# Attention scores of two heads at a time, each contracted over its own 32 rows of the array

## The chip, the core and the metric

The kernel runs on one core of a Trainium2 chip. The metric is the device time of one execution in microseconds, the median of several runs; the profile is one further execution, recorded instruction by instruction.

## What is computed

The kernel is a decoder of 16 sequences of 128 tokens and 128 channels: a four-layer state-space block, a cross attention ("cross0"), a local attention block, a causal attention, a second cross attention ("cross1") and a quantised MLP, each followed by a residual and a layer norm. The change concerns two of them, cut to this:

```
# cross0: 8 heads of 16 channels, keys and values from a context, padded keys masked
k, v = split(ctx @ W_src.T + b_src);  q = x @ W_tgt.T + b_tgt
attn = softmax(where(mask, q_h . k_h / 4, -inf))
out  = concat([x, attn @ v_h]) @ W_out.T + b_out
# causal: 16 heads of 8 channels
q, k, v = split(x @ w_attn.T + b_attn)
attn = softmax(where(tril, q_h . k_h / sqrt(8), -1e9))
out  = (attn @ v_h) @ w_proj.T + b_proj
```

## The kernel before

The sequences are worked on in four quads of four (`QB = 4`, so `QT` = 512 tokens), one `run` of `attention_phase` for each, with a barrier between them. Queries `qT` and keys `kT` are held transposed: 128 channels on the partitions, 512 tokens along them. A score of one head must contract over that head's channels alone (16 or 8 of the 128). The kernel gets this by masked copies of the keys: `split(h)` (line 1166, VectorE) multiplies `kT` by a column of `head_rows`, which is 1 on the rows of head h and 0 elsewhere, into `kz[:, h]`. The matmul of head h then contracts all 128 rows of `qT` with `kz[:, h]`.

A quad's `run` has two parts. Ahead of the loop: transpose of the tokens, projections to keys (line 1053), queries (1056) and values (1060), their evictions by ScalarE and VectorE, four `split`s, and the values' bias (1177) and, in cross0, their mask (1181). TensorE starts on scores when the values are evicted. Then the loop over heads (8 or 16), on four engines that run beside each other and wait by semaphore:

- TensorE, `att_tensor`: `scores(h)` is the mask (line 684, one bf16 matmul of 512 columns) and for each of the four sequences one f32 matmul of 128 columns (line 686), which the chip runs as two weight loads and two matmuls, so eight of each. `transposed(h)` is four transposes of the probabilities (line 695), `weighted(h)` four f32 matmuls with the values (line 707, 9 or 17 columns, again eight instructions of each kind). The order is scores(0), scores(1), and then for each h: scores(h+2), transposed(h), weighted(h-1). Three banks (0, 1, 6) hold scores.
- VectorE, `att_vector`: for each h, `split(h+4)`, in heads 1 and 3 a part of the last quad's layer norm, the row maxima (line 766), the subtraction (line 776), and once `G` heads (4 in cross0, 8 in causal) are weighted, `finish`: reciprocal (755) and multiply (757). `finish` waits for the value matmuls of its G heads with everything behind it on VectorE queued; it is called after the subtraction of head G+1.
- ScalarE, `att_scalar`: exponential of head h (734), then the copy of the transposed probabilities of head h-1 (729).
- GpSimd only takes part in the layer norm (lines 112, 114).

At the end, line 1075 transposes the result and the next run begins with the output projection (line 944). `local_phase` and cross1 use the same `att_tensor`, without the change.

Of the kernel before, what the change touches and what calls it, by code (L numbers as in the profile page):

```python
# [15 lines left out]
P = 128  # L16
NB = 16
T = 128
C = 128
BANK = 512  # L20
QB = 4
QT = QB * T
# [647 lines left out]
ATT_SEMS = "scores_done scores_used probs_ready pt_done pt_used pv_done o_used".split()  # L670


def att_tensor(pe, q, ps, a, H, dh, G, mask, score_banks=(0, 1, 6), others=None, before_scores=None, before_values=None):

    NS = len(score_banks)

    def scores(h):
        bank = ps[:, score_banks[h % NS], :]
        if before_scores:
            before_scores(h)  # L680
        if h >= NS:
            pe.wait_ge(q["scores_used"], h - NS + 1)
        if mask is not None:
            pe.matmul(bank, mask[0], mask[1], start=True, stop=False)
        for b in range(QB):
            ins = pe.matmul(bank[:, b * T:(b + 1) * T], a["qT"][:, h * dh // P, b * T:(b + 1) * T],  # L686
                            a["kz"][:, h, b * T:(b + 1) * T], start=(mask is None and b == 0), stop=(b == QB - 1))
        ins.then_inc(q["scores_done"], 1)

    def transposed(h):  # L690
        pe.wait_ge(q["probs_ready"], h + 1)
        if h >= 2:
            pe.wait_ge(q["pt_used"], h - 1)
        for b in range(QB):
            ins = pe.transpose(ps[:, PT_BANKS[h % 2], b * T:(b + 1) * T], a["prob"][:, h % NPR, b, 0:T], a["ident"][:, :])
        ins.then_inc(q["pt_done"], 1)

    def weighted(h):
        g, slot = h % G, (h // G) % 2
        pe.wait_ge(q["pt_used"], h + 1)  # L700
        if before_values:
            before_values(h)
        if g == 0 and h // G >= 2:
            pe.wait_ge(q["o_used"], h // G - 1)
        bank = ps[:, O_BANKS[slot], 0:QB * G * (dh + 1)].rearrange("p (b g d) -> p b g d", b=QB, g=G)
        for b in range(QB):
            ins = pe.matmul(bank[:, b, g, :], a["pT"][:, h % 2, b * T:(b + 1) * T], a["vo"][:, b, h, :],
                            start=(g == 0 and b == 0), stop=(g == G - 1 and b == QB - 1))
        ins.then_inc(q["pv_done"], 1)

    for h in range(NS - 1):
        scores(h)
    for h in range(H):
        if others:
            others(h)
        if h + NS - 1 < H:
            scores(h + NS - 1)
        transposed(h)
        if h >= 1:
            weighted(h - 1)  # L720
    weighted(H - 1)
# [60 lines left out]
        done += 1  # L782


def att_buffers(s, H, dh, G, width=T):
    return dict(
        qT=s.sb("qT", [P, H * dh // P, QT]), kz=s.sb("kz", [P, H, QT]), vo=s.sb("vo", [P, QB, H, dh + 1]),
        prob=s.sb("prob", [P, NPR, QB, width]), pT=s.sb("pT", [P, 2, QT]), mx=s.sb("mx", [P, 2, QB]),
        rec=s.sb("rec", [P, QB, G]), osb=s.sb("osb", [P, QB, H * dh]), oT=s.sb("oT", [P, H * dh // P, QT]),
    )  # L790


def attention_phase(nc, k, d, kind):
# [3 lines left out]
    H, dh, G = dict(cross0=(8, 16, 4), causal=(16, 8, 8), cross1=(16, 64, 1))[kind]  # L797
# [5 lines left out]
    width = T + (kind == "cross1")  # L803
# [3 lines left out]
    with ExitStack() as ctx:  # L807
        s = Scope(nc, ctx, kind)
        W, rows = d["weights"].W, d["weights"].rows
        a = att_buffers(s, H, dh, G, width)  # L810
        a["ident"] = ident
        xq = s.sb("xq", [P, QB, C])
        xT = s.sb("xT", [P, QT])
# [6 lines left out]
        null = None  # L820
# [4 lines left out]
        if kind == "cross1":  # L825
# [4 lines left out]
            null = dict(scores=s.sb("nullsc", [P, QB, H]), part=s.sb("nullpart", [P, 2, QB, dh + 1]))  # L830
# [3 lines left out]
        q = {n: s.sem(n) for n in names}  # L834
        ps = s.banks()
# [77 lines left out]
        def run(quad, now, before, more=False):  # L913
# [7 lines left out]
            with nc.Block(no_gpsimd_drain=True) as block:  # L921
# [112 lines left out]
                else:  # L1034
                    @block.tensor
                    def _(pe):
                        ar, dr = a_ring(), d_ring()
                        if before:
                            project_out(pe, dr.fill(pe)).then_inc(q["d_done"], 1)
                        if not now:  # L1040
                            return
                        pe.wait_ge(q["xq_ready"], 1)
                        bank = ar.fill(pe)
                        for b in range(QB):
                            ins = pe.transpose(bank[:, b * T:(b + 1) * T], xq[:, b, :], ident[:, :])
                        ins.then_inc(q["a_done"], 1)
                        keys = lambda kc: ctq[:, kc, :] if KC == 2 else xT[:, :]
                        if kind == "causal":
                            pe.wait_ge(q["a_used"], 1)
                        kring = dr if kind == "cross0" else ar  # L1050
                        bank = kring.fill(pe)
                        for kc in range(KC):
                            ins = pe.matmul(bank, wk[:, kc, :], keys(kc), start=(kc == 0), stop=(kc == KC - 1))
                        ins.then_inc(kring.done, 1)
                        pe.wait_ge(q["a_used"], 1)
                        pe.matmul(kring.fill(pe), wq, xT[:, :], start=True, stop=True).then_inc(kring.done, 1)
                        bank = dr.fill(pe)
                        for b in range(QB):
                            for kc in range(KC):
                                ins = pe.matmul(bank[:, b * C:(b + 1) * C], keys(kc)[:, b * T:(b + 1) * T], wv[:, kc, :], start=(kc == 0), stop=(kc == KC - 1))  # L1060
                        ins.then_inc(q["d_done"], 1)
                        ar.drained(pe)
                        dr.drained(pe)
                        if kind == "cross0":
                            mask = (k["masks"][:, 2 * P:3 * P], mneg[:, :])
                            pe.wait_ge(q["mneg_ready"], 1)
                        else:
                            mask = (k["identb"][:, :], bc(k["masks"][:, 0:P].unsqueeze(1), [P, QB, P]))

                        att_tensor(pe, q, ps, a, H, dh, G, mask, before_scores=lambda h: pe.wait_ge(q["kz_ready"], h + 1))  # L1070
                        pe.wait_ge(q["o_used"], H // G)
                        pe.wait_ge(q["pt_used"], H)
                        bank = ar.fill(pe)
                        for b in range(QB):
                            ins = pe.transpose(bank[:, b * T:(b + 1) * T], a["osb"][:, b, :], ident[:, :])
                        ins.then_inc(q["a_done"], 1)
# [31 lines left out]
                def _(dve):  # L1108
                    ch = Chain(dve, q["dve_step"])
# [54 lines left out]
                    if kind != "cross1":  # L1164
                        def split(h):
                            dve.tensor_scalar(a["kz"][:, h, :], kT[:, :], head(h), None, ALU.mult).then_inc(q["kz_ready"], 1)
# [2 lines left out]
                            dve.wait_ge(q["d_used"], kT_at)  # L1169
                        else:  # L1170
                            dve.wait_ge(q["a_used"], 2)
                        for h in range(4):
                            split(h)
                        bank = dr.take(dve).rearrange("p (b h d) -> p b h d", b=QB, h=H)
                        bv = bc(rows[:, 0, :].rearrange("p (h d) -> p h d", h=H).unsqueeze(1), [P, QB, H, dh])
                        vo = a["vo"][:, :, :, 0:dh]
                        ins = dve.tensor_tensor(vo, bank, bv, ALU.add)
                        if kind == "cross0":
                            ch.link(ins)
                            mc = mcol[:, bass.ds(quad * QB, QB)].unsqueeze(2).unsqueeze(3)  # L1180
                            ins = dve.tensor_tensor(vo, vo, bc(mc, [P, QB, H, dh]), ALU.mult)
                        ins.then_inc(q["d_used"], 1)

                    def others(h):
                        if kind != "cross1" and h + 4 < H:
                            split(h + 4)
                        if before:
                            finish_before(h)

                    att_vector(dve, ch, q, ps, a, H, dh, G, null, (0, 1) if null else (0, 1, 6), others)  # L1190
            s.barrier()

        run(0, True, False, KC == 2)
# [760 lines left out]
        quantised_mlp_phase(nc, k, mlp, out)  # L1954


def head_rows(H, dh):

    return (np.arange(P)[:, None] // dh == np.arange(H)[None, :]).astype(np.float32)


def chunked(a):

    return a.reshape(-1, P, a.shape[1]).transpose(1, 0, 2).reshape(P, -1)


def layouts(i):

    f = np.float32
    d = {}  # L1970
# [13 lines left out]
    def chunks(a):  # L1984
# [17 lines left out]
    d["mask_t"] = i["mask_BxS2_fk1"].T  # L2002
    d["mask_r"] = i["mask_BxS2_fk1"].reshape(-1)
    ws, bs = i["L0_xattn_W_src"].T, i["L0_xattn_b_src"]
    d["c0_w"] = np.concatenate([i["L0_xattn_W_tgt"].T, chunked(ws[:, :C]), chunked(ws[:, C:]), chunked(i["L0_xattn_W_out"].T),
                                i["L0_xattn_b_tgt"][:, None], bs[:C, None], head_rows(8, 16)], 1)
    d["c0_rows"] = np.stack([bs[C:], i["L0_xattn_b_out"]])
    wa, ba = i["L1_attn_w_attn"].T, i["L1_attn_b_attn"]
    d["ca_w"] = np.concatenate([wa, i["L1_attn_w_proj"].T, ba[:C, None], ba[C:2 * C, None], head_rows(16, 8)], 1)
    d["ca_rows"] = np.stack([ba[2 * C:], i["L1_attn_b_proj"]])  # L2010
    wkv = i["L1_xattn_Wkv"]
    d["c1_w"] = np.concatenate([i["L1_xattn_Wq"], chunked(wkv[:, :1024]), chunked(wkv[:, 1024:]), chunked(i["L1_xattn_Wout"])], 1)
    d["c1_rows"] = np.stack([i["L1_xattn_ln_scale"], i["L1_xattn_ln_bias"]])
# [43 lines left out]
```

## Time and profile before

| what | value |
|---|---|
| median of three runs | 3000.7 us (2992.92 to 3004.63) |
| profiled execution | 3001.13 us, span 2999.3 us |
| granted TensorE clock, mean of the span | 0.835 |
| cross0, its four loops over heads | lie between 1194.6 and 1326.6 us |
| causal, its four loops over heads | lie between 2035.3 and 2235.9 us |
| first causal loop, mask of head 0 to transpose of the result | 2035.28 to 2074.73 us |
| third cross0 loop, likewise | 1266.34 to 1289.97 us |

The span is what the profile covers, from the first to the last instruction; the profiled execution's own time is 1.8 us more. Busy times of the engines overlap, so they do not add up to the span.

### The profile page before, as it was taken

To read this page: it belongs to the slowest core of one execution; us is meant where nothing else is said; L and a number is where in the kernel's file an instruction comes from. 1 tells how busy PE (TensorE), PEld (TensorE's weight loads), DVE (VectorE), ACT (ScalarE), POOL (GpSimd) and SP (SyncE) were. 2 spreads that over 40 slices of the span, in tenths; PEclk is the share of its full clock that TensorE was granted. 3 is DMA by queue.
4 is the path that set the end of the run, shared out by engine and by line. 5 is a ranking of instruction groups with operands and counts; after the bars stand their busy time and mean duration, and the time that the engine had idled before them with its cause. 6 is when DMAs were issued, how large, how long until landed. Compare 5 with 4: busy or idle time off the path is not lost. (4 is left out here: it accounts for less than half of the span.)

```text
span 2999.3 us, 31220 instructions
## 1 busy us (share of the span) xinstructions
PE 2130.1 (71%) x9713; PEld 1344.4 (45%) x9726; DVE 2021.3 (67%) x3518; ACT 1312.0 (44%) x2070; POOL 1382.6 (46%) x1243
## 2 busy tenths in 40 slices
PE   4777777766777773866777577768979999944552
PEld 1322222222322322764555255557876677633441
DVE  4888788888888896656666466656654445645467
ACT  4555555455555540223444244423434334523663
POOL 3999899989989994004444444410001111110001
PEclk8888887888888887878988788888889999955895
DMA  3334333333433431000000000001000000000000
GB/s 118 127 128 140 116 127 119 120 130 127 140 123 127 127 127 36 21 13 14 1 0 0 24 0 0 0 0 45 0 1 15 1 8 7 1 0 0 1 1 14
DMA packets 43643, 157.44 MB, mean 52 GB/s; under 512 B 3456, under 2 KB 5248, under 8 KB 43008
## 3 DMA queue, kind: packets, MB, share of 16 engines
q1 hardware_dynamic: 43520, 156.07, 15.8%
q8 instruction: 44, 0.72, 0.1%
q14 instruction: 79, 0.65, 0.1%
HBM read 153.96 MB, written 2.10 MB: 52 GB/s over the span
## 5 line engine op out<-in xcount | busy, mean ns | idle before, releaser
L565 PE MATMUL m_ps<-m_hc,ident 128*128 128x512 f32 x1024 | 606.9, 709 | 286.9 <-POOL m_hc L518 253.9
L518 POOL TENSOR_TENSOR m_hc<-m_h,m_rows 128x512 f32<-128x512 f32 x512 | 656.8, 1304 | 49.2 <-DVE m_h L466 49.1
L565 PEld LDWEIGHTS m_ps<-m_hc,ident 128*128 128x128 f32 x1024 | 199.8, 217 | 646.2 <-POOL m_hc L518 484.1
L508 POOL TENSOR_TENSOR m_dBu<-m_dtu,m_rows 128x512 f32<-128x512 f32 x256 | 331.1, 1294 | 32.1 <-issue 23.0
L466 DVE TENSOR_TENSOR_SCAN m_h<-m_ps,m_dBu 128x512 f32<-128x512 f32 x256 | 310.5, 1213 | 42.2 <-ACT m_ps L534 37.9
L466 DVE TENSOR_TENSOR_SCAN m_h<-m_dA,m_ps 128x512 f32<-128x512 f32 x256 | 306.3, 1196 | 1.0
L534 ACT ACTIVATE m_ps<-m_dt,m_A 128x508 f32<-128x508 f32 x256 | 174.9, 683 | 154.1 <-DVE m_h L466 153.6
L534 ACT ACTIVATE m_dA<-m_dt,m_A 128x508 f32<-128x508 f32 x256 | 182.3, 714 | 95.1 <-DVE m_h L466 80.0
L1630 PE MATMUL q_ps<-q_junk,q_bits 128*128 128x256 bf16 x800 | 121.7, 313 | 119.2 <-DVE q_junk L1665 119.2
L459 DVE TENSOR_TENSOR m_ps<-m_ps,m_rows 128x512 f32<-128x512 f32 x256 | 178.2, 696 | 24.7 <-issue 8.3
L1099 POOL TENSOR_TENSOR cross_nullpart<-cross_prob,cross_nv 128x260 f32<-128x260 f32 x64 | 40.3, 629 | 306.8 <-DVE cross_osb L757 175.3
L1492 POOL TENSOR_TENSOR f_turned<-f_raw,f_tab 128x256 f32<-128x256 f32 x64 | 48.0, 750 | 275.2 <-ACT f_raw L1458 275.2
L766 DVE TENSOR_REDUCE cross_mx<-cross_ps 128x4 f32<-128x512 f32 x96 | 65.8, 686 | 126.3 <-PE cross_ps L686 126.3
L1630 PEld LDWEIGHTS q_ps<-q_junk,q_bits 128*128 128x128 bf16 x800 | 81.6, 109 | 140.3 <-DVE q_junk L1665 125.0
L734 ACT ACTIVATE cross_prob<-cross_prob 128x516 f32<-128x516 f32 (+1 forms) x96 | 60.7, 632 | 184.6 <-DVE cross_prob L776 184.6
L1725 POOL PARTITION_ALL_REDUCE q_most<-q_step x2 | 0.7, 368 | 301.5 <-DVE q_step L1707 301.5
L1498 POOL TENSOR_TENSOR f_rn<-f_rn,neghalf 128x8 f32<-128x8 f32 x64 | 118.5, 1852 | 5.3
L276 PE MATMUL m_ps<-m_hT,m_convw 128*128 128x512 f32 x256 | 120.3, 593 | 0.0
L1412 PE MATMUL f_ps<-ident,f_raw 128*128 128x128 f32 x256 | 47.5, 315 | 96.4 <-DVE f_raw L1536 96.4
L686 PE MATMUL cross_ps<-cross_kz,cross_qT 128*128 128x128 f32 x768 | 105.4, 282 | 12.3 <-issue 9.1
L686 PEld LDWEIGHTS cross_ps<-cross_kz,cross_qT 128*128 128x128 f32 x768 | 101.9, 197 | 24.5 <-issue 16.5
L1670 DVE TENSOR_REDUCE q_total<-q_ps 128x1 f32<-128x256 f32 x64 | 27.1, 424 | 109.3 <-PE q_ps L1632 109.3
(342 smaller groups left out, 4811.1 us busy)
## 6 DMA issues: line engine op xcount, KB each, us to landing
m_rows<-m_rows_dram SPq DMA_DIRECT2D x128, 1024.0 KB, 5.3
cross_ctq<-in_ctx SPq DMA_DIRECT2D x8, 512.0 KB, 4.1
f_W<-in_f_w SPq DMA_DIRECT2D x2, 1604.0 KB, 6.3
w_W<-in_c_w SPq DMA_DIRECT2D x1, 3072.0 KB, 9.8
m_taps<-in_mamba_taps SPq DMA_DIRECT2D x4, 512.0 KB, 7.0
m_Wp<-in_mamba_w SPq DMA_DIRECT2D x4, 443.0 KB, 6.3
X<-in_x SPq DMA_DIRECT2D x1, 1024.0 KB, 4.8
m_rows_dram<-m_v SPq DMA_DIRECT2D x16, 64.0 KB, 1.6
```

The costliest lines, as they stand in the source:

```text
L276: ins = pe.matmul(held[0], convw[:, c, tap, :], hT[:, :, tap:tap + T], start=(tap == 0), stop=(tap == 3))
L459: dve.tensor_tensor(term_of(g), ps[:, DTU0_BANK, :], row_of(g, 0), ALU.mult).then_inc(q["dbu0_done"], 1)
L466: dve.tensor_tensor_scan(h[:, g % H_SLOTS, :], decay_of(g), term_of(g), 0.0, ALU.mult, ALU.add).then_inc(q["scan_done"], 1)
L508: pool.tensor_tensor(term_of(g), dtu1[:, f % 2, :], row_of(g, 0), ALU.mult).then_inc(q["dbu1_done"], 1)
L518: pool.tensor_tensor(hc[:, g % 6, :], h[:, g % H_SLOTS, :], row_of(g, 1), ALU.mult).then_inc(q["hc_done"], 1)
L534: act.activation(tokens(decay_of(g))[:, :, 1:T], tokens(dt[:, f % 2, g % MC, :])[:, :, 1:T], ACT.Exp, scale=A[:, g % MC, i // MC:i // MC + ...
L565: pe.matmul(ps[:, g % MC, :], ident[:, :], hc[:, g % 6, :], start=(i < MC), stop=(i >= NK - MC)).then_inc(q["acc_done"], 1)
L686: ins = pe.matmul(bank[:, b * T:(b + 1) * T], a["qT"][:, h * dh // P, b * T:(b + 1) * T], a["kz"][:, h, b * T:(b + 1) * T], start=(mask is ...
L734: act.activation(pr, pr, ACT.Exp, scale=scale).then_inc(q["probs_ready"], 1)
L766: chain.link(dve.tensor_reduce(mx, s, AX.X, ALU.max))
L1498: pool.tensor_tensor(rn[:, i % 3, :], rn[:, i % 3, :], neghalf[:, 0:H], ALU.pow).then_inc(q["rn_ready"], 1)
L1630: pe.matmul(ranks, ones["bit"][:, :], flags[:, c * W:(c + 1) * W], start=(c == 0), stop=False)
```

## The change

The scores of cross0 and causal are made for two heads at once (`scores_of_two`), each head's matmul over 32 partitions only. Head s of the original order becomes number `s % 4 * (H/4) + s // 4` in a new order of columns, `head_columns`, which is applied to the values' weights and to the rows of the output weights on the host. Queries and keys keep their place. In the new order the heads 0, 1, 2, 3 lie in rows 0 to 31, 32 to 63, 64 to 95 and 96 to 127, and so on with heads 4 to 7. Within 32 rows there are still 2 (cross0) or 4 (causal) heads, so masked copies are still needed, but only `held` = 2 or 4 of them instead of 8 or 16, since one copy serves four heads, one in each group of rows.

TensorE's order becomes: scores of heads 0 and 1; then for each even h the scores of h+2 and h+3, transposed(h), weighted(h-1), transposed(h+1), weighted(h). A pair begins with two masks over all 128 rows and goes on with four sequences, in each the two heads in turn. Four banks (0, 1, 6, 7) hold scores. VectorE makes 2 copies ahead of the loop instead of 4, and none (cross0) or 2 (causal) in it instead of 4 or 12.

```diff
-def att_tensor(pe, q, ps, a, H, dh, G, mask, score_banks=(0, 1, 6), ...):
+TILE_BANKS = (0, 1, 6, 7)
+def in_tiles(H, dh):
+    held = H // 4
+    return [s % 4 * held + s // 4 for s in range(H)]
+def att_tensor(pe, q, ps, a, H, dh, G, mask, score_banks=(0, 1, 6), ..., tiled=False):
+    def scores_of_two(h):
+        if before_scores:
+            before_scores(h)
+        if h >= NS:
+            pe.wait_ge(q["scores_used"], h - NS + 2)
+        banks = [ps[:, score_banks[(h + e) % NS], :] for e in range(2)]
+        for e in range(2):
+            pe.matmul(banks[e], mask[0], mask[1], start=True, stop=False)
+        for b in range(QB):
+            tok = slice(b * T, (b + 1) * T)
+            for e in range(2):
+                group, kept = (h + e) % 4, (h + e) // 4
+                rows = slice(32 * group, 32 * group + 32)
+                ins = pe.matmul(banks[e][:, tok], a["qT"][rows, 0, tok], a["kz"][rows, kept, tok], start=False, stop=(b == QB - 1))
+                if b == QB - 1:
+                    ins.then_inc(q["scores_done"], 1)
...
-    for h in range(NS - 1):
-        scores(h)
+    if tiled:
+        scores_of_two(0)
+    else:
+        for h in range(NS - 1):
+            scores(h)
     for h in range(H):
-        if h + NS - 1 < H:
+        if tiled and h % 2 == 0 and h + 2 < H:
+            scores_of_two(h + 2)
+        if not tiled and h + NS - 1 < H:
             scores(h + NS - 1)
...
-        a = att_buffers(s, H, dh, G, width)
+        held = 32 // dh if kind != "cross1" else H
+        a = att_buffers(s, H, dh, G, width, held)
...
-                        att_tensor(pe, q, ps, a, H, dh, G, mask, before_scores=lambda h: pe.wait_ge(q["kz_ready"], h + 1))
+                        att_tensor(pe, q, ps, a, H, dh, G, mask, TILE_BANKS, before_scores=lambda h: pe.wait_ge(q["kz_ready"], h // 4 + 1), tiled=True)
...
-                        for h in range(4):
+                        for h in range(2):
                             split(h)
...
-                        if kind != "cross1" and h + 4 < H:
-                            split(h + 4)
+                        if kind != "cross1" and h < held - 2:
+                            split(h + 2)
...
-def head_rows(H, dh):
-    return (np.arange(P)[:, None] // dh == np.arange(H)[None, :]).astype(np.float32)
+def slot_rows(dh):
+    return (np.arange(P)[:, None] % 32 // dh == np.arange(32 // dh)[None, :]).astype(np.float32)
+def head_columns(H, dh):
+    return np.concatenate([np.arange(h * dh, (h + 1) * dh) for h in in_tiles(H, dh)])
```

## Rows read from the trace of the kernel before

**Rows 1.** The page: span and busy time of the engines.
```profile
span 2999.3 us, 31220 instructions
PE 2130.1 (71%) x9713; PEld 1344.4 (45%) x9726; DVE 2021.3 (67%) x3518; ACT 1312.0 (44%) x2070; POOL 1382.6 (46%) x1243
```

**Rows 2.** Busy time in stretches: third cross loop, causal loops 1 and 2, a part at half clock.
```profile
core 0: us, PE busy (x) PEld busy (x) DVE busy (x) ACT busy (x) POOL busy (x), PEclk, DMA share, GB/s
1266.30:1290.00 23.70, 20.92 (x166) 20.37 (x169) 15.55 (x36) 9.06 (x16) 1.56 (x2) 0.92 0.10 33
2035.30:2074.70 39.40, 38.52 (x336) 37.56 (x336) 27.63 (x48) 18.80 (x32) 0.00 (x0) 1.00 0.04 13
2086.70:2128.00 41.30, 40.18 (x323) 39.19 (x324) 29.01 (x58) 18.24 (x32) 1.56 (x2) 0.92 0.01 1
2095.20:2102.00 6.80, 6.80 (x35) 6.71 (x34) 5.06 (x10) 2.38 (x5) 0.00 (x0) 0.50 0.01 2
```

**Rows 3.** Timeline of TensorE, one head of the first causal quad: start, length, engine.
```profile
2044.06 0.18 PEld L684 LDWEIGHTS causal_ps<-masks,identb 128*128 128x128 bf16 x1
2044.17 0.38 PE L684 MATMUL causal_ps<-masks,identb 128*128 128x512 bf16 x1
2044.39 1.05 PE L686 MATMUL causal_ps<-causal_kz,causal_qT 128*128 128x128 f32 x8
2045.28 0.60 PE L695 MATMUL causal_ps<-ident,causal_prob 128*128 128x128 f32 x4
2045.60 0.97 PEld L707 LDWEIGHTS causal_ps<-causal_vo,causal_pT 128*128 128x128 f32 x8
2046.41 0.18 PEld L684 LDWEIGHTS causal_ps<-masks,identb 128*128 128x128 bf16 x1
```

**Rows 4.** Instructions on the causal PSUM banks and key copies: ns min/median/max.
```profile
L686 PE MATMUL causal_ps<-causal_kz,causal_qT x512: 270/275/422, 2035.5 to 2230.0; 128*128 128x128 f32 x171
L707 PEld LDWEIGHTS causal_ps<-causal_vo,causal_pT x512: 186/192/337, 2040.9 to 2234.7; 128*128 128x128 f32 x171
L1166 DVE TENSOR_SCALAR causal_kz<-causal_kT,wa_W x64: 475/476/487, 2032.3 to 2222.1; 128x512 f32<-128x512 f32 x64
```

**Rows 5.** Timeline, start of the second causal quad's loop.
```profile
2086.68 0.38 PE L684 MATMUL causal_ps<-masks,identb 128*128 128x512 bf16 x1 [0.83 <-issue]
2087.98 0.69 DVE L766 TENSOR_REDUCE causal_mx<-causal_ps 128x4 f32<-128x512 f32 x1 [1.01 <-PE causal_ps L686]
2093.00 0.66 PE L695 MATMUL causal_ps<-ident,causal_prob 128*128 128x128 f32 x4 [1.12 <-ACT causal_prob L734]
2094.39 0.38 PE L684 MATMUL causal_ps<-masks,identb 128*128 128x512 bf16 x1
```

**Rows 6.** Timeline, DVE and TensorE ahead of the fourth cross quad's loop.
```profile
1299.49 1.95 PE L1060 MATMUL cross_ps<-w_W,cross_ctq 128*128 128x128 f32 x16
1300.36 1.66 DVE L1166 TENSOR_SCALAR cross_kz<-cross_kT,w_W 128x512 f32<-128x512 f32 x4
1301.94 0.68 DVE L1177 TENSOR_TENSOR cross_vo<-cross_ps,w_rows 128x512 f32<-128x512 f32 x1
```

**Rows 7.** Timeline, third cross quad around the first finish.
```profile
1281.33 0.26 DVE L755 RECIPROCAL cross_rec<-cross_ps 128x16 f32<-128x16 f32 x1 [2.17 <-PE cross_ps L707]
1281.36 1.05 PE L686 MATMUL cross_ps<-cross_kz,cross_qT 128*128 128x128 f32 x8
1283.40 0.63 ACT L734 ACTIVATE cross_prob<-cross_prob 128x512 f32<-128x512 f32 x1 [2.28 <-DVE cross_prob L776]
1284.08 0.65 PE L695 MATMUL cross_ps<-ident,cross_prob 128*128 128x128 f32 x4 [0.44 <-ACT cross_prob L734]
1285.47 0.63 PE L695 MATMUL cross_ps<-ident,cross_prob 128*128 128x128 f32 x4
```

**Rows 8.** Timeline, first causal quad around the first finish.
```profile
2058.47 0.36 DVE L755 RECIPROCAL causal_rec<-causal_ps 128x32 f32<-128x32 f32 x1 [2.17 <-PE causal_ps L707]
2061.75 0.64 PE L695 MATMUL causal_ps<-ident,causal_prob 128*128 128x128 f32 x4
```

More of the change, by code:

```diff
@@ L670, with att_tensor @@
 ATT_SEMS = "scores_done scores_used probs_ready pt_done pt_used pv_done o_used".split()
-def att_tensor(pe, q, ps, a, H, dh, G, mask, score_banks=(0, 1, 6), others=None, before_scores=None, before_values=None):
-    NS = len(score_banks)
+TILE_BANKS = (0, 1, 6, 7)
+def in_tiles(H, dh):
+    held = H // 4
+    return [s % 4 * held + s // 4 for s in range(H)]
+def att_tensor(pe, q, ps, a, H, dh, G, mask, score_banks=(0, 1, 6), others=None, before_scores=None, before_values=None, tiled=False):
+    NS = len(score_banks)
+    def scores_of_two(h):
[14 more added lines that the diff above has]
+                    ins.then_inc(q["scores_done"], 1)
     def scores(h):
@@ L782, in att_vector, with att_buffers @@
         done += 1
-def att_buffers(s, H, dh, G, width=T):
+def att_buffers(s, H, dh, G, width=T, keys=None):
     return dict(
-        qT=s.sb("qT", [P, H * dh // P, QT]), kz=s.sb("kz", [P, H, QT]), vo=s.sb("vo", [P, QB, H, dh + 1]),
+        qT=s.sb("qT", [P, H * dh // P, QT]), kz=s.sb("kz", [P, keys or H, QT]), vo=s.sb("vo", [P, QB, H, dh + 1]),
         prob=s.sb("prob", [P, NPR, QB, width]), pT=s.sb("pT", [P, 2, QT]), mx=s.sb("mx", [P, 2, QB]),
@@ L1184, in others @@
                     def others(h):
-                        if kind != "cross1" and h + 4 < H:
-                            split(h + 4)
+                        if kind != "cross1" and h < held - 2:
+                            split(h + 2)
                         if before:
                             finish_before(h)
-                    att_vector(dve, ch, q, ps, a, H, dh, G, null, (0, 1) if null else (0, 1, 6), others)
+                    att_vector(dve, ch, q, ps, a, H, dh, G, null, (0, 1) if null else TILE_BANKS, others)
             s.barrier()
@@ L2004, in layouts @@
     ws, bs = i["L0_xattn_W_src"].T, i["L0_xattn_b_src"]
-    d["c0_w"] = np.concatenate([i["L0_xattn_W_tgt"].T, chunked(ws[:, :C]), chunked(ws[:, C:]), chunked(i["L0_xattn_W_out"].T),
-                                i["L0_xattn_b_tgt"][:, None], bs[:C, None], head_rows(8, 16)], 1)
-    d["c0_rows"] = np.stack([bs[C:], i["L0_xattn_b_out"]])
+    by_tile = head_columns(8, 16)
+    out0 = i["L0_xattn_W_out"].T
+    out0 = np.concatenate([out0[:C], out0[C:][by_tile]], 0)
+    d["c0_w"] = np.concatenate([i["L0_xattn_W_tgt"].T, chunked(ws[:, :C]), chunked(ws[:, C:][:, by_tile]), chunked(out0),
+                                i["L0_xattn_b_tgt"][:, None], bs[:C, None], slot_rows(16)], 1)
+    d["c0_rows"] = np.stack([bs[C:][by_tile], i["L0_xattn_b_out"]])
     wa, ba = i["L1_attn_w_attn"].T, i["L1_attn_b_attn"]
-    d["ca_w"] = np.concatenate([wa, i["L1_attn_w_proj"].T, ba[:C, None], ba[C:2 * C, None], head_rows(16, 8)], 1)
-    d["ca_rows"] = np.stack([ba[2 * C:], i["L1_attn_b_proj"]])
+    by_tile = head_columns(16, 8)
+    d["ca_w"] = np.concatenate([wa[:, :2 * C], wa[:, 2 * C:][:, by_tile], i["L1_attn_w_proj"].T[by_tile], ba[:C, None], ba[C:2 * C, None], slot_rows(8)], 1)
+    d["ca_rows"] = np.stack([ba[2 * C:][by_tile], i["L1_attn_b_proj"]])
     wkv = i["L1_xattn_Wkv"]
```

## The prediction

> **What bounds the kernel now.** I read the page's busy times first, then the stretches of the two attentions, then the timeline of one head. Over the span no engine is full: TensorE 71%, VectorE 67% [rows 1]. The change touches eight loops over heads, and what bounds those is what matters. The busy times by stretch [rows 2] show the reader that a causal loop is TensorE's: 38.5 of 39.4 us busy against 27.6 for VectorE and 18.8 for ScalarE; in the third cross loop TensorE is busy 20.9 of 23.7, so about a tenth is waiting.
>
> The timeline of one head [rows 3] says what TensorE does. Mask to mask is 2044.06 to 2046.41, 2.35 us. Mask matmul to first score matmul: 0.22. Scores: 2044.39 to 2045.28, 0.89 for eight, 0.111 each. Transposes: four at 0.11, 0.44. The rest, 0.81, is the values. So scores cost a head 1.10 with the mask, transposes and values together 1.25. A score matmul takes 275 ns from start to end but the next starts 111 ns later [rows 3, 4]: its last 0.165 us overlap the following one, as long as that follows freely. The values tell the limit of weight loads: eight last 0.97 with the last one 0.19, so they start 0.111 apart although their matmuls have only 9 columns [rows 3, 4]. A weight load of 128 f32 columns therefore holds the loading path 0.11 us, just what the 128-column score matmul holds the array. That matters: halving the matmuls' time is worth nothing if the loads still stand in line.
>
> **The change, part by part.** I call S2 the time of the scores of two heads; before it is 2 x 1.10 = 2.20.
>
> *Masks:* two as before, 2 x 0.215 = 0.43.
>
> *Score instructions:* the same 16 loads and 16 matmuls; contracting 32 rows instead of 128 saves no column. In program order head A gives two load-matmul pairs, then head B two. If the two groups of rows load and multiply independently, A's second matmul runs beside B's first and B's second beside A's next, so four matmuls take two slots: 8 slots and one at the edge, 0.9 to 1.0 us. If B's load starts only behind A's second matmul, four take about 2.5 slots, 1.1 us. If the loads share one path, 16 x 0.111 = 1.78. No row has two matmuls on different rows, so 0.9 and 1.78 are the bounds; I take 0.95, because operands of different partitions reach different rows of the array, and keep 1.78 as a rival.
>
> *Changes between 128 and 32 rows:* two per pair of heads. Bounds: nothing, if the next instructions follow as now; or that each time the array empties (the 0.165 tail) and the next load (0.11) is not hidden, 0.27 each, 0.55 per pair. No row shows one. I take 0.3 per pair, the middle. Here a rule is weighed that speaks against the change: no two neighbouring matmuls of the trace differ in rows, so the trace says nothing for or against. The Trainium skill, "TensorEngine Tiling (Array Packing)", section "Tiling Modes", says that changing the mode (not merely the tile) drains the engine, and that tiles load and multiply in parallel; by it the sum would stand near the 0.55 end, without it near zero.
>
> So S2 = 0.43 + 0.95 + 0.3 = 1.7, with 1.4 and 2.0 as ends; the work of two heads falls from 4.7 to 4.2 us.
>
> *Start of a loop.* The first maximum starts 1.30 us after the first mask (2086.68 to 2087.98) [rows 5]. Now the mask pair, the change and both heads' scores come before it: 0.43 + 0.15 + 0.95 + 0.165 = 1.7, later by 0.4 (0.25 to 0.55). Until head 0's values are weighted the loop is a chain of latencies (maximum, subtraction, exponential, transpose: the transpose of head 1 had waited 1.12 us at 2093.00, and the fifth mask starts at 2094.39) [rows 5]. TensorE's saving there vanishes and the 0.4 is added in full.
>
> *Causal, then TensorE-bound.* From that point the old loop has 12 single scores, 13.2 us; the new one six pairs, 6 x 1.7 = 10.2. Saved 3.0. Once in the loop VectorE's `finish` holds it: from the reciprocal to the transpose of head 10 is 2058.47 to 2061.75, 3.28, with one `split` of about 0.42 in it that goes; with 0.18 from the end of the value matmuls, 3.04 [rows 8]. TensorE then has 1.25 + 1.7 = 2.95 to do: a wait of 0.1. Elsewhere VectorE needs 1.3 us a head and TensorE 2.1. Net per quad -3.0 + 0.4 + 0.1 = -2.5; four quads -10.
>
> *Cross0.* Up to the values of head 3 (heads 4 to 7's scores): three singles behind the start become two pairs, 3.3 to 3.4, so +0.1. Then the reader is to see the key row of this case. VectorE waits for head 3's values with heads 6's and 7's scores queued behind; the reciprocal starts at 1281.33, head 6's exponential at 1283.40, its transpose at 1284.08 after a 0.44 wait, and head 7's at 1285.47 [rows 7]. This chain is set by VectorE and ScalarE. In it TensorE did scores 7 (from 1281.36), transposed(5), weighted(4); now scores 7 are done before, so it merely waits 1.1 us longer. All saving in the tail is lost. Ahead of the loop two copies fewer: the four end when the values' bias starts, at 1301.94, and the projection's matmuls end at 1299.49 + 1.95 = 1301.44, so the bias starts some 0.42 us sooner [rows 6]. In causal the bias waits for TensorE and the same edit gives nothing. Net per quad 0.1 + 0.4 - 0.4 = +0.1.
>
> *Copies in the loop:* 12 fewer on VectorE per causal quad at 0.476 us [rows 4] lie beside TensorE's work, except the one counted. If VectorE were the bound they would be worth 0.42 each; it is not. Fewer columns of weights to load, nothing: loaded long before.
>
> Sum: -10 + 0.3 = about -10 us. The profiled execution took 3001.1 against a median of 3000.7, so the sum goes from either: 2991.
>
> **Rivals.**
>
> *A. Overlap, nothing paid for switching.* S2 = 1.4, start +0.25, `finish` wait 0.4 (3.04 against 2.65). Causal 4 x (8.4 - 13.2 + 0.25 + 0.4) = -17; cross0 4 x (2.8 - 3.3 + 0.25 - 0.42) = -3. 2981. For it: the weights of the next matmul are loaded ahead everywhere in the trace.
>
> *B. Weight loads stand in line (the other side).* The 0.111 between loads with tiny matmuls [rows 3, 4] is the mechanism: if one path serves all rows, S2 = 0.43 + 1.78 + 0.3 = 2.5, and the first maximum waits for both heads, +1.2. Causal 4 x (15.1 - 13.2 + 1.2) = +12; cross0 4 x (5.0 - 3.3 + 1.2 - 0.42) = +10. 3023, with 3012 to 3031 for switching at nothing and 0.55. It decides from S2 above 2.0, where causal's gain no longer pays for the starts. The change's point, two heads at a time, would then not happen.
>
> *C. TensorE's clock.* The second causal loop had 6.8 us at half clock, in which 34 loads passed that take 3.8 us at full clock, so 3.0 lost [rows 2]; it fell after the waits at the loop's start [rows 2, 5]. The new loops wait more at the start and in cross0's tail, and put less into the array. If each of eight loops got 10 us more at 1.2 instead of 2.4 GHz, 8 x 4.4 = +35, less the 10: 3026. One such stretch more or less is noise of 3 us in any case.
>
> **How the numbers follow.** Forecast case (overlap with a price for switching) 0.45, A 0.22, B 0.26, C 0.05, the rest 0.02. 15 us (0.5%) is about what a measurement of this kernel tells from no change. The forecast case spans -18 to -2 by its bounds and is "same" nearly always: 0.38 of its 0.45, 0.05 faster, 0.02 slower. A is faster in 0.16 of 0.22. B is slower in 0.18 of 0.26, else same; C slower. Faster 0.21, same 0.52, slower 0.27. The likeliest case alone gives 2983 to 3001. The range must take in most of A and B: 2976 to 3026, which leaves out the top of B and of C and a lucky clock.
>
> **What the profile after would show.** Right: in the causal loop the second head's score matmuls start a few tens of ns behind the first's, 16 in about 1 us, mask to mask of pairs 4.2 us, a loop of about 37 us where it was 39.4; cross0's loops no shorter, with a wait of 1.5 us at head 6's transpose. B: 16 loads 0.11 apart, pairs 5.0 us. The switching price is the gap between the second mask and the first score matmul beyond 0.215, and that ahead of the transposes. What would make me wrong: matmuls of both heads still one after another, score matmuls longer than 275 ns when two run at once, or longer stretches at half clock.

## The result and the profile after

The changed kernel takes **3127.0 us** (median of four, 3119.2 to 3130.7) against 3002.7 (2992.9 to 3008.7, four runs of the kernel before): 1.041 times the time, 95% interval 1.038 to 1.045. It is slower by some 124 us, where 2991 and a range up to 3026 had been forecast. Its profiled execution took 3119.2 us. Single executions over 1.5% above the fastest of their kernel are left out of the ratios below (one each in experiments 7, 8 and 9: 3079.4, 3391.4 and 3838.0 us).

From the page of the changed kernel, the span, the busy times and the row of TensorE's granted clock in 40 slices (tenths of full speed); the first two answer to [rows 1]:

```profile
span 3117.4 us, 31121 instructions
PE 2243.2 (72%) x9726; PEld 1421.9 (46%) x9726; DVE 1992.7 (64%) x3446; ACT 1309.7 (42%) x2070; POOL 1380.7 (44%) x1243
PEclk8888888888888876658898789965557999965896
```

The span grew by 118.1 us, TensorE's busy time by 113.1 (from 2130.1), though its instructions are the same 9.7 thousand. VectorE's fell by 28.6. The clock row has 6, 6, 5 in slices 16 to 18 (cross0) and 6, 5, 5, 5 in slices 27 to 30 (causal). The windows of the changed kernel, cross0's loops 1 and 3 and then causal's loops 1, 2 and 4 (columns as in [rows 2]; the third causal loop is like the fourth, 64.2 us at 0.55):

```profile
core 0: us, PE busy (x) PEld busy (x) DVE busy (x) ACT busy (x) POOL busy (x), PEclk, DMA share, GB/s
1191.70:1222.10 30.40, 28.05 (x169) 24.30 (x169) 11.86 (x20) 9.07 (x16) 0.00 (x0) 0.61 0.08 27
1280.30:1312.70 32.40, 28.88 (x168) 25.09 (x169) 14.02 (x32) 9.08 (x16) 1.27 (x2) 0.60 0.07 24
2066.80:2129.80 63.00, 60.49 (x336) 52.66 (x336) 23.50 (x38) 18.23 (x33) 0.00 (x0) 0.54 0.02 8
2141.90:2206.10 64.20, 60.49 (x336) 52.66 (x336) 25.67 (x50) 18.11 (x32) 1.27 (x2) 0.54 0.00 1
2291.00:2355.20 64.20, 60.53 (x337) 52.67 (x337) 25.60 (x50) 18.10 (x32) 1.27 (x2) 0.55 0.00 0
```

The reader is to see two columns. The clock is 0.54 or 0.55 in every causal loop, where before it was 1.00 in the first and 0.91 in the second (the second's row in [rows 2], 41.3 us at 0.92, ends 2.7 us before the loop does; the whole is 44.1 us): nearly all of each loop runs at 1.2 instead of 2.4 GHz. And TensorE is busy 60.5 of 64.2 us all the same, so it does not stand idle. If c is a loop's mean clock, 2(1-c) of it passed at 1.2 GHz. Worked out so over all eight loops, the kernel before spent 21 us at the lower level (12 in cross0, 9 in causal), the changed one 338 (105 and 233). Cross0's loops last 127.7 us in sum where they lasted 90.6, causal's 255.6 where they lasted 164.8: together 127.9 more. That is the span's 118.1 and 9.8 beyond it, which came back outside the loops: 4.3 between the loops of the two attentions, the rest in small parts ahead of cross0, between the two stages and behind causal.

The start of the second causal loop at full clock, and one pair of heads later at half clock, in the changed kernel's timeline (start, length; for the old start [rows 5], for one old head [rows 3]):

```profile
2141.97 0.59 PE L696 MATMUL causal_ps<-masks,identb 128*128 128x512 bf16 x2 [0.83 <-issue]
2142.49 0.97 PEld L702 LDWEIGHTS causal_ps<-causal_kz,causal_qT 32*128 32x128 f32 x16 [0.42 <-issue]
2142.49 1.16 PE L702 MATMUL causal_ps<-causal_kz,causal_qT 32*128 32x128 f32 x16
2143.59 0.60 PE L696 MATMUL causal_ps<-masks,identb 128*128 128x512 bf16 x2
2143.68 0.69 DVE L800 TENSOR_REDUCE causal_mx<-causal_ps 128x4 f32<-128x512 f32 x1 [1.42 <-PE causal_ps L702]
2145.82 0.43 PEld L724 LDWEIGHTS causal_ps<-ident,causal_prob 128*128 128x128 f32 x4 [0.73 <-ACT causal_prob L768]
2148.71 1.12 PE L724 MATMUL causal_ps<-ident,causal_prob 128*128 128x128 f32 x4 [2.23 <-ACT causal_prob L768]
2151.18 1.01 PE L696 MATMUL causal_ps<-masks,identb 128*128 128x512 bf16 x2
2152.13 2.08 PE L702 MATMUL causal_ps<-causal_kz,causal_qT 32*128 32x128 f32 x16
2154.14 1.11 PE L724 MATMUL causal_ps<-ident,causal_prob 128*128 128x128 f32 x4
2159.06 1.01 PE L696 MATMUL causal_ps<-masks,identb 128*128 128x512 bf16 x2
```

At full clock the mechanism is the forecast one. From the masks (2141.97) to the next masks (2143.59) two heads' scores take 1.62 us; the 16 weight loads of both heads pass in 0.97, their matmuls in 1.16. The second head's matmul starts 7 ns behind the first's (at 2142.705 and 2142.712, say), and the next two 0.11 later. VectorE's first maximum starts 1.71 us after the first mask. The waits of the starting chain are longer than before: 2.23 us ahead of the second head's transposes where [rows 5] have 1.12, and 0.73 (of the weight load) ahead of the first's. From there to the end of the loop the clock is low: masks to masks, a whole pair, 7.88 us (2151.18 to 2159.06), with scores of 2.08, against 4.7 for two heads in [rows 3]. The lengths of all score instructions, ns minimum, median and maximum, show the same, for the median load is 328 where the shortest is 181 and the median matmul 416 where [rows 4] have 275:

```profile
L702 PEld LDWEIGHTS causal_ps<-causal_kz,causal_qT x512: 181/328/333, 2067.4 to 2342.0; 32*128 32x128 f32 x171
L702 PE MATMUL causal_ps<-causal_kz,causal_qT x512: 270/416/578, 2067.4 to 2342.2; 32*128 32x128 f32 x171
```

Cross0's chain around its first `finish`, fourth loop, is of the length it had, even with TensorE at half clock:

```profile
1349.22 0.26 DVE L789 RECIPROCAL cross_rec<-cross_ps 128x16 f32<-128x16 f32 x1 [7.71 <-PE cross_ps L736]
1351.98 1.12 PE L724 MATMUL cross_ps<-ident,cross_prob 128*128 128x128 f32 x4 [0.34 <-ACT cross_prob L768]
```

Reciprocal to head 6's transposes: 2.76 us, against 2.75 in [rows 7], with a wait of 0.34 where 1.5 was forecast; TensorE, at half speed, has used up the time. What did change is the wait ahead of the reciprocal, 7.71 us where it was 2.17: VectorE now waits for TensorE's half-clock work.

### The profile page after: what moved, and what is told of

It reads as the page before. It is cut to its first block and busy times, and to the rows that moved or that the text cites. A ratio compares the mean times of both kernels' runs of the same rounds, so it can differ in the third digit from the quotient of the medians.

```text
span 3117.4 us, 31121 instructions
## 1 busy us (share of the span) xinstructions
PE 2243.2 (72%) x9726; PEld 1421.9 (46%) x9726; DVE 1992.7 (64%) x3446; ACT 1309.7 (42%) x2070; POOL 1380.7 (44%) x1243
## 5 line engine op out<-in xcount | busy, mean ns | idle before, releaser
L736 PE MATMUL cross_ps<-cross_vo,cross_pT 128*128 128x65 f32 (+1 forms) x768 | 119.7, 300 | 0.0
L736 PEld LDWEIGHTS cross_ps<-cross_vo,cross_pT 128*128 128x128 f32 x768 | 118.8, 236 | 1.0
```

## The experiments

The open question: what keeps the clock down? Four parts of the change could: the 32 contracted rows; the new order (pairs, with longer waits at the start); the two changes between 128 and 32 rows in each pair; two matmuls running at once on different rows. Each kernel is timed against the kernel before on its own chip; ratios carry their 95% intervals.

**1. The order alone.** Pairs and four banks as in the changed kernel, but every score contracts 128 rows with one masked copy per head:

```diff
+ROWS = 128          # 32 in the changed kernel
-    held = H // 4
-    return [s % 4 * held + s // 4 for s in range(H)]
+    n = P // ROWS
+    return [s % n * (H // n) + s // n for s in range(H)]
...
-                group, kept = (h + e) % 4, (h + e) // 4
-                rows = slice(32 * group, 32 * group + 32)
+                group, kept = (h + e) % n, (h + e) // n
+                rows = slice(ROWS * group, ROWS * group + ROWS)
```

> The changed kernel with its order of work, pairs of heads and four banks kept, but each score matmul over all 128 rows of 8 or 16 masked key copies, as before. Theory ROWS (matmuls over 32 rows are what lets TensorE's clock fall): the loops return to a granted clock of 0.85 to 1.0 and the time to about 3010 us (2.2 us per pair as before, the first maximum of each of eight loops 1 us later). Theory SWITCH (the two changes between 128 and 32 rows per pair, with their gaps, let it fall): also about 3010. Theory ORDER (the longer wait at a loop's start, and pairs, let it fall): clock near 0.55 in the causal stretch and at least 3100 us.

Measured: 3029.1 us, 1.010 (1.008 to 1.013). Its windows of the second causal and third cross loop, then one causal pair of its timeline:

```profile
2110.50:2154.30 43.80, 40.50 (x336) 38.76 (x336) 29.52 (x60) 18.35 (x32) 1.26 (x2) 0.96 0.00 1
1273.10:1303.00 29.90, 25.36 (x169) 24.13 (x169) 15.55 (x36) 9.16 (x16) 1.26 (x2) 0.79 0.08 26
2078.18 0.59 PE L698 MATMUL causal_ps<-masks,identb 128*128 128x512 bf16 x2
2078.61 1.95 PE L705 MATMUL causal_ps<-causal_kz,causal_qT 128*128 128x128 f32 x16
2082.92 0.59 PE L698 MATMUL causal_ps<-masks,identb 128*128 128x512 bf16 x2
```

The causal clock is back, 0.96 and 43.8 us. The pair takes 4.74 us (2078.18 to 2082.92) and its scores 1.95 for 16 matmuls one behind the other, so what 32 rows give at full clock is 1.16 against 1.95. In cross0 the order does cost time and clock: 29.9 us at 0.79 in the third loop, where the kernel before took 23.7 at 0.92 [rows 2]. Over all loops the order costs 23 us in cross0 and 8 in causal. Not all of it is clock: cross0's loops pass 43 us at half clock where it was 12, which at the 0.44 us that the prediction took for each is 14 of the 23; the rest is the longer start and order themselves. So the order on 128 rows has about 31 us of the loss (1.0102 x 3002.7 = 3033), and going from 128 to 32 rows in that order the other 94 (3127 less 3033), what the overlap saves already taken off.

**2. The changes of row count, with full scores.** Kernel 1 and, ahead of each pair's masks, one matmul of four columns over 32 rows:

```diff
+        pe.matmul(banks[0][:, 0:4], a["qT"][0:32, 0, 0:T], a["qT"][0:32, 0, 0:4], start=True, stop=True)
         for e in range(2):
             pe.matmul(banks[e], mask[0], mask[1], start=True, stop=False)
```

> The kernel with all 128 rows in pairs, and ahead of each pair's masks one matmul over 32 rows with 4 columns, whose output is overwritten: two changes of rows per pair as in the changed kernel, with next to no work over 32 rows. Theory SWITCH: the clock in the causal stretch falls to about 0.55 as in the changed kernel, and the time is over 3100 us. Theory ROWS: the clock stays at 0.85 or above; 48 pairs cost 0.3 to 0.6 us each more than without, 3025 to 3040 us.

Measured: 3048.8 us, 1.019 (1.015 to 1.022).

```profile
2118.70:2164.50 45.80, 43.12 (x351) 40.94 (x350) 29.20 (x60) 18.34 (x32) 1.26 (x2) 0.96 0.00 1
2082.57 0.38 PE L697 MATMUL causal_ps<-causal_qT 32*128 32x4 f32 x2
2087.71 0.38 PE L697 MATMUL causal_ps<-causal_qT 32*128 32x4 f32 x2
```

As many changes as in the changed kernel, and the causal clock stays at 0.92 to 0.99 in the four loops. The changes are not the cause. The time is 9 us above the range named. A pair takes 5.14 us (2082.57 to 2087.71), 0.40 more than in kernel 1, for two changes and the two tiny matmuls with their loads.

The kernel before has such changes too, in its state-space block, where f32 matmuls over 40 rows stand between others over 128 (timeline of TensorE):

```profile
156.10 1.02 PE L565 MATMUL m_ps<-m_hc,ident 128*128 128x512 f32 x2
157.05 1.12 PE L287 MATMUL m_ps<-m_v,m_Wp 40*128 40x512 f32 x2
158.10 1.13 PE L565 MATMUL m_ps<-m_hc,ident 128*128 128x512 f32 x2
```

Two of the same rows start 0.43 us apart (together they last 1.02, one alone 0.59), so two in a row would take 0.86. They take 1.05 (157.05 to 158.10): 0.2 us for each change, 0.4 for two, as here.

**3. Less overlap.** The changed kernel with the two loops exchanged, so that one head's scores are issued behind the other's, on 32 rows:

```diff
-        for b in range(QB):
-            for e in range(2):
+        for e in range(2):
+            for b in range(QB):
```

> The changed kernel with the four sequences of one head ahead of those of the other, still over 32 rows each: no overlap of the two heads. Theory ROWS: the clock stays at about 0.55 in the causal stretch and the scores of a pair take 16 x 0.213 = 3.4 us instead of 1.9: some 1.5 us for each of 192 pairs over both attentions and all quads less what is hidden, 3200 us or more, less if the pair is overlapped anyhow. Theory DENSITY (the clock falls because the overlap makes TensorE's score phase short, not because of the rows): the clock returns to 0.85 or above and the time is near 3025 us.

Measured: 3148.0 us, 1.050 (1.047 to 1.052), short of the 3200 that had been named; its expectation counts 192 pairs, and there are 48.

```profile
2160.80:2229.80 69.00, 66.31 (x337) 58.72 (x337) 25.65 (x50) 18.10 (x32) 1.26 (x2) 0.56 0.00 1
2105.78 1.01 PE L698 MATMUL causal_ps<-masks,identb 128*128 128x512 bf16 x2
2106.72 2.80 PEld L705 LDWEIGHTS causal_ps<-causal_kz,causal_qT 32*128 32x128 f32 x16 [0.84 <-issue]
2109.74 0.29 PEld L727 LDWEIGHTS causal_ps<-ident,causal_prob 128*128 128x128 f32 x2 [0.22 <-issue]
```

The overlap is not gone, for the second head's matmuls start when five of the first's eight have (16 loads in 2.80 us; one behind the other at the 0.213 of the expectation they would take 3.4). But over half of it is, and the clock is as low (0.51 to 0.56 in the four loops). So it is not the overlap that keeps it down. The overlap still pays: from masks to transposes is 3.96 us here (2105.78 to 2109.74) and 2.96 in the changed kernel (2151.18 to 2154.14), both at half clock.

**4. Two groups of 64 rows.** The changed kernel with `ROWS = 64` in the lines of experiment 1: the two heads of a pair cover the whole array, and 4 and 8 copies are held.

> The changed kernel with two groups of 64 rows instead of four of 32: twice as many key copies held (4 and 8), the two heads of a pair in the two halves of the array. Theory ROWS, if a matmul counts by the share of the array it covers: two heads over 64 rows cover all of it, the clock returns to 0.85 or more in the causal stretch, and the time is 2980 to 2995 us. Theory SWITCH: the same two changes per pair, clock near 0.55, about 3127 us.

Measured: 3008.1 us, 1.003 (1.001 to 1.005).

```profile
2052.80:2089.80 37.00, 34.42 (x337) 29.47 (x337) 24.90 (x42) 18.34 (x32) 0.00 (x0) 0.99 0.03 12
2099.80:2140.80 41.00, 37.24 (x337) 31.85 (x337) 27.11 (x54) 18.39 (x32) 1.26 (x2) 0.91 0.00 1
1271.80:1297.70 25.90, 20.77 (x169) 17.47 (x169) 14.76 (x34) 9.18 (x16) 1.26 (x2) 0.85 0.09 30
2068.14 0.59 PE L698 MATMUL causal_ps<-masks,identb 128*128 128x512 bf16 x2
2068.66 1.16 PE L705 MATMUL causal_ps<-causal_kz,causal_qT 64*128 64x128 f32 x16
2069.76 0.66 PE L727 MATMUL causal_ps<-ident,causal_prob 128*128 128x128 f32 x4
2072.35 0.59 PE L698 MATMUL causal_ps<-masks,identb 128*128 128x512 bf16 x2
2106.55 1.12 PE L727 MATMUL causal_ps<-ident,causal_prob 128*128 128x128 f32 x4 [2.22 <-ACT causal_prob L771]
1291.58 0.66 PE L727 MATMUL cross_ps<-ident,cross_prob 128*128 128x128 f32 x4 [1.51 <-ACT cross_prob L771]
```

Sixteen matmuls in 1.16 us, masks to transposes 1.62 (2068.14 to 2069.76), the pair 4.21 (to 2072.35), and the clock at 0.99 and 0.91. The first causal loop takes 37.0 us where it took 39.4 [rows 2]. In causal, everything that the change was to do happens here without its loss.

This is the closest comparison of the case, for TensorE has the same instructions in the same order as in the changed kernel and only the rows differ. The starts are alike too: the second head's transposes of the second loop wait 2.22 us (2.23 in the changed kernel), and the clock falls there in both. But here it comes back, and some 7 us of the 41.0 pass at half clock, where 59 of 64.2 do over 32 rows. Nor is TensorE busier: 34.4 of 37.0 us in the first loop at 0.99.

Cross0 still pays for the order: its third loop takes 25.9 us at 0.85, the four 108.6 against 90.6, and the time lies 13 us above the range named. At full clock its tail is as forecast, with a wait of 1.51 us ahead of head 6's transposes (1291.58).

**5. 64 rows, one head behind the other.** Kernel 4 with the exchanged loops of experiment 3: as many rows per matmul, but for the most part only half of the array at a time.

> Both attentions over 64 rows, but the four sequences of one head ahead of those of the other, so that half of the array is at work at a time. Theory COVER (the clock follows rows at work over time, and two heads over 32 rows are too little): half the array for 1.8 us of a pair is as much as the whole for 0.9, so the clock holds as in the overlapped run with 64 rows (causal stage at half clock for about 50 us); the time is about 3008 + 48 x 0.6 = 3035 us. Theory that only the whole array at once counts: half clock in the causal loops, over 3100 us.

Measured: 3105.4 us, 1.034 (1.029 to 1.039), from two executions.

```profile
2061.20:2101.20 40.00, 38.53 (x336) 33.82 (x336) 24.92 (x42) 18.23 (x33) 0.00 (x0) 0.99 0.04 14
2111.20:2181.50 70.30, 67.60 (x336) 59.84 (x336) 27.25 (x54) 18.10 (x32) 1.26 (x2) 0.55 0.00 1
2068.70 1.71 PE L705 MATMUL causal_ps<-causal_kz,causal_qT 64*128 64x128 f32 x16
```

The first causal loop holds the clock (0.99, 40.0 us). The second loses it at the waits of its start and does not get it back (0.55, 70.3 us), and so do the third and fourth. Holding the clock and regaining it differ. The time is what was named for "only the whole array at once counts", but by that the first loop should have been low too. The heads overlap in part here as well (16 matmuls in 1.71 us, between the 1.16 of kernel 4 and the 1.95 of kernel 1).

**6. Does full-array work bring it back?** The changed kernel, with two more mask matmuls in each pair (they only write what the mask overwrites):

```diff
+        for _ in range(2):
+            pe.matmul(banks[0], mask[0], mask[1], start=True, stop=True)
         for e in range(2):
             pe.matmul(banks[e], mask[0], mask[1], start=True, stop=False)
```

> The changed kernel, over 32 rows, with the first mask matmul of each pair issued two more times (128 rows, 512 columns, the last one counts): 0.43 us more work per pair at full clock, 20 us in all 48 pairs. Theory ROWS (the clock follows how much of the array is at work over time, and can be held up with full matmuls): part of the half-clock time in the loops goes, from about 58 us of each causal loop to below 30, and the time falls under 3080 us although work is added. Theory TILE (any row of 32-row matmuls drags the clock down whatever else runs): clock unchanged, 3127 + 48 x 0.85 = 3168 us.

Measured: 3127.0 us, 1.0405 (1.037 to 1.044), the time of the changed kernel although it has 96 matmuls of 512 columns more.

```profile
2084.60:2124.40 39.80, 37.68 (x353) 31.00 (x353) 23.38 (x38) 18.37 (x33) 0.00 (x0) 1.00 0.03 13
2136.20:2205.00 68.80, 65.55 (x353) 53.85 (x353) 25.58 (x50) 18.09 (x32) 1.26 (x2) 0.56 0.00 1
```

The first causal loop now runs at 1.00 and takes 39.8 us instead of 63.0; the other three stay at 0.54 to 0.56. The time is neither of those named (under 3080, or 3168), and one loop of four in one profile is thin evidence by itself; cross0's loops got longer, 138.0 us for 127.7.

**7. Four more.** The same with `range(4)`.

> The changed kernel, over 32 rows, with four more mask matmuls per pair: 0.86 us more work per pair at full clock. With two more, one of four causal loops held full clock. Theory COVER: with four more all causal loops hold it but for their start, each 42 to 46 us, and the time falls to 3040 to 3070 us although 41 us of work are added. Theory that something else let one loop run at full clock: three of four causal loops still at half, over 3150 us.

Measured: 3043.8 us, 1.011 (1.008 to 1.014). The profiled execution, 3079.4, was the longest of its four: its mean clock was 0.821, that of the others 0.826 to 0.835, so its loops are upper values. Causal loops 1, 2 and 4:

```profile
2064.20:2108.90 44.70, 43.01 (x368) 34.50 (x368) 23.48 (x38) 18.49 (x33) 0.00 (x0) 0.94 0.03 11
2121.60:2180.20 58.60, 55.70 (x368) 43.02 (x369) 25.62 (x50) 18.17 (x32) 1.26 (x2) 0.73 0.00 1
2264.50:2318.10 53.60, 50.69 (x368) 39.46 (x368) 25.66 (x50) 18.25 (x32) 1.26 (x2) 0.81 0.00 0
```

The time is in the range named, but the loops are not as named (42 to 46 us each): the first is, the others take 53.6 to 58.6. The clock now returns part of the way through a loop (0.73 and 0.81). The kernel has 192 matmuls more than the changed one and is some 90 us faster (1.0414 less 1.0111, of 3002.7): here more work over the full array bought clock.

**8. Where the loss lies.** Causal as changed (32 rows), cross0 wholly as before.

```diff
+ROWS = {(8, 16): 128, (16, 8): 32}      # by (heads, channels)
...
-att_tensor(..., TILE_BANKS, ..., tiled=True)
+att_tensor(..., TILE_BANKS if kind == "causal" else (0, 1, 6), ..., tiled=kind == "causal")
```

> Causal in pairs over 32 rows as in the changed kernel, cross0 wholly as before. If causal alone carries its own loss (its stage grew by 88 us), 3080 to 3095 us, and cross0's stage is back at 145 us.

Measured: 3095.9 us, 1.029 (1.024 to 1.034). Its causal loops take 63.0, 64.2, 64.2 and 64.2 us, to the tenth those of the changed kernel, so what cross0 does leaves causal's loss as it is: some 87 us in causal (0.0288 x 3002.7) and the rest of the 124 in cross0. The time is 1 us above the range named.

**9. The best of the parts.** Causal pairs over 64 rows, cross0 as before (`(16, 8): 64` in the edit above).

> Causal in pairs over 64 rows, cross0 wholly as before (single scores, 128 rows, three banks). The causal stage of the run with 64 rows was 203.5 us against 213.7, the cross0 stage 161 against 145. Theory that the two stages' times add: before less 10 us, 2985 to 2993 us, a ratio of 0.996 to 0.998.

Measured: 2996.3 us, 0.997 (0.995 to 0.999): 0.3% below the kernel before, a gain that the interval only just tells from none. The ratio is in the range named, the time 3 us above it.

```profile
2044.70:2081.70 37.00, 34.41 (x337) 29.48 (x337) 24.92 (x42) 18.34 (x32) 0.00 (x0) 0.99 0.04 14
2091.70:2132.70 41.00, 37.23 (x337) 31.84 (x337) 27.10 (x54) 18.38 (x32) 1.56 (x2) 0.91 0.00 1
```

The second loop (0.91, 41.0 us) has the stretch at half clock behind the start that the kernel before had too. Over the four loops 160.2 us against 164.8, though the starts now wait longer.

**10. Filling the starts.** Kernel 9 with masks multiplied into an unused bank while TensorE waits at a loop's start:

```diff
+        if filler and h in filler:      # {0: 3, 1: 6} causal, {1: 4} cross0
+            for _ in range(filler[h]):
+                pe.matmul(ps[:, O_BANKS[0], :], mask[0], mask[1], start=True, stop=True)
```

> Causal over 64 rows in pairs, cross0 as before, and matmuls of 512 columns over 128 rows into a bank not yet in use where TensorE waits at a loop's start: in causal three ahead of the first transposes and six ahead of the second, in cross0 four ahead of the second. Theory GAPS (the 7.5 us at half clock in causal loops 2 to 4 follow from the waits at their start): they go, 3.3 us each, the time is 5 to 12 us below that without filling, 2984 to 2991 us. Theory COVER alone: the same, as the filling is full-array work too. If the clock at the start is set by what lies ahead of the loop instead: no change, about 2996 us, or 1 to 3 us worse where the filling delays the transposes.

Measured: 3000.0 us, 0.9985 (0.997 to 1.000). Causal loops 2 and 3 (the fourth is like the second, 39.2 us at 0.97):

```profile
2095.60:2134.60 39.00, 37.04 (x345) 30.93 (x345) 27.05 (x54) 18.21 (x32) 1.26 (x2) 0.97 0.01 1
2147.30:2192.20 44.90, 42.94 (x346) 36.34 (x346) 27.05 (x54) 18.25 (x32) 1.26 (x2) 0.83 0.00 0
```

Two of the three lost their stretch at half clock (0.97, 39.0 us); the third got a longer one (0.83, 44.9 us). In sum nothing is gained over kernel 9, and none of the times named came out; cross0's loops take 96.3 us against 94.4 there. Why that loop fell is not settled.

## Why the prediction was wrong

**The step that failed** is TensorE's clock: the sum to 2991 has no term for it, and the rival that has one is far too small. Rival C had seen the mechanism (longer waits at the start, less put into the array) and priced it at 10 us more of half clock in each of eight loops, with a chance of 0.05. Measured are 317 us more in the eight, about 40 each. At the 0.44 us that the prediction took for each microsecond at half clock that is +139, and less the 10 us of the mechanism +129; the loops grew by 127.9. So the price per microsecond was good, and what was wrong is the length. The prediction took the stretch of [rows 2], which heals after 6.8 us, as the size of such a stretch in any kernel. But what heals it was part of what the change removes: with 32 rows the clock falls at the same waits and stays down until the loop ends, and with 64 rows, at the same waits, it comes back (experiment 4). The forecast of "same" rested on that.

**Point by point:**

- *S2 = 1.7 (1.4 to 2.0):* measured 1.62, in the changed kernel and with 64 rows. A pair takes 4.21 at full clock, forecast 4.2.
- *The overlap, 0.95:* 16 loads in 0.97, 16 matmuls in 1.16 against 1.95 on 128 rows. Rival B fell: the two groups load and multiply beside each other, 7 ns apart. The Trainium skill, "TensorE: Matmul & The Clock Gate", Part 3, "The mechanism", has a weight load overlap with running matmuls only when its row group differs. By the records of this case loads and matmuls also run beside each other on the same 128 rows (37.56 and 38.52 busy of 39.4 us, [rows 2]); what only a second group gave is the shorter time for 16.
- *Switching, 0.3 per pair:* 0.40 by experiment 2, tiny matmuls included. The gap that the prediction named as the price is 0.31 us from second mask to first score matmul (2142.18 to 2142.49), 0.09 beyond 0.215. Rival A, nothing paid, fell as well. The prediction says that no row shows a change and that no two neighbouring matmuls of the trace differ in rows. That is a wrong reading: the state-space block of the kernel before has such neighbours, at 0.2 us for each change (experiment 2), so the term could have been read instead of bounded. By the Trainium skill, "TensorEngine Tiling (Array Packing)", section "Tiling Modes", a change of mode drains the engine; the trace agrees in that the first load over 32 rows came only after the loading path had been idle for 0.42 us (2142.49).
- *Start, +0.4:* first maximum 1.71 us after the first mask, forecast 1.7.
- *Copies:* the prediction has 12 fewer in a causal loop; there are 10 (2 for 12), the other 2 stood ahead of it. Nothing hangs on it.
- *Causal -10:* no row of the changed kernel can show it. With 64 rows the first loop takes the forecast 37.0 us; the four take 159.8 against 164.8 with some 14 us more at half clock, which at 0.44 are worth 6, so 11 at equal clock.
- *Cross0 +0.3:* the chain around `finish` kept its length as argued (2.76 against 2.75). But cross0 loses clock with the new order even on 128 and 64 rows. With 64 its loops grew by 18 us, of which 15 are clock at 0.44 (46 us at half clock against 12). This was no term of the sum. Why cross0 loses it was not tested apart.

**The cause, as far as it is shown.** With TensorE's order and banks equal, 128 rows (experiment 1) or twice 64 at once (4) keep or restore the clock in causal, and 32 rows do not, in turn or one behind the other (3). The changes of row count (2) are cleared, and the overlap (3) as far as it was taken away. The waits at the start let the clock fall, but with 64 rows it comes back from the same waits (4). More full-array work in the same loop restores it by degrees (6, 7). The busy share of the profile does not decide: 60.5 of 64.2 us at 0.54, against 34.4 of 37.0 at 0.99 with 64 rows. The Trainium skill, "TensorE: Matmul & The Clock Gate", Part 1, "What's actually happening", has the clock set by how busy the engine was of late; busy in the profile's sense does not tell these loops apart, and the measurement decides. Why the rows matter to the clock stays open, and so does why half of the array at a time holds it in a first loop and does not regain it in the next (5). Each reading of a loop's clock is from one profiled execution; what repeats is that the same causal part over 32 rows gave the same four loops in two kernels (8), and over 64 rows in pairs loops of 37.0 and 41 us in two (4, 9).

## What to carry to other kernels

A matmul over 32 rows is no shorter (270 ns against 275), and in a TensorE-bound loop it can cost the engine's clock; before narrowing a contraction, look at what else in the loop fills the array. Where two heads are to run at once, two groups of 64 rows gave all of the overlap and kept the clock in causal, though cross0 lost by the order. And a stretch at half clock that heals in the old kernel is a warning, not a unit of price: ask whether what heals it survives the change. And look for a price in every stage of the trace before bounding it: the switch was there, in a block that the change does not touch.

## What was not expected of the hardware

Adding matmuls made a kernel faster: four more masks per pair, 3127 to 3044 us. The same loop can hold full clock from a first loop's start and not regain it in the next (40.0 and 70.3 us in experiment 5, 39.8 and 68.8 in 6). And 16 f32 score matmuls on groups of rows in turn take 1.16 us whether the groups have 32 or 64 rows. And with one head issued behind the other, the second head's matmuls on their own rows started before the first head's last ones (experiments 3 and 5), although these stand ahead of them in the program.
